# Splitting the score matmuls around half of W1, and moving one of two attention copies from VectorE to ScalarE in 16 steps

## The chip, the cores and the metric

The kernel runs on one core of a Trainium2 chip. The metric is the device time of one execution in microseconds (us). The kernel before took 3307.64 us, the median of three runs (3303.78 to 3307.83).

A core has five engines that run side by side and wait for each other by semaphores: TensorE (PE; PEld is its weight load), VectorE (DVE), ScalarE (ACT), GpSimd (POOL), and SyncE (SP), which only issues DMAs here. Matmul results land in PSUM; everything else stands in SBUF. In this kernel each engine has its own written-out list of instructions, in an order fixed by hand.

## The reference

`x` is 2 sequences of 1024 rows of 128 numbers, all float32. A stack of six layers (attention, then a feed-forward network) is applied, then a recurrence, then the same stack again:

```
x = x + 0.5 * stack(layernorm(x))
x = x + recurrence(layernorm(x))
x = x + 0.5 * stack(layernorm(x))

stack: six times
    x = attn_layer(shift_tokens(x), Wqkv[i], q_scale[i], k_scale[i], Wo[i]) + x
    x = ffn_layer(shift_tokens(x), ln_g[i], ln_b[i], W1[i], b1[i], W2[i], b2[i]) + x

attn_layer: qkv = x @ Wqkv; 16 heads of 64
    q, k = l2norm(q) * qs, l2norm(k) * ksc, both rotated by position
    each window of 32 rows sees itself and the window before, masked by position
    p = softmax(8 * q @ k.T);  out = (p @ v) @ Wo

ffn_layer: xn = (x - mean) / sqrt(var + 1e-5) * g + b
    a, gate = split(xn @ W1 + b1, 2)
    return a * gelu(gate) @ W2 + b2

recurrence: h = x @ w_in.T + b_in
    s[t] = sigmoid(a) * s[t-1] + b * h[t];  return s @ w_out.T + b_out
```

`shift_tokens` takes the second 64 columns from the row before.

## The kernel before

Rows go in tiles of 128 (`P`): 16 tiles, 12 layers, so 192 tiles of work (`T`). A software pipeline runs over them: in step `s` each engine does the stages of several tiles, tile `s - lag` for the lags `L_X` to `L_F2` (0 to 6). All 198 steps are written out one behind the other, and the function `step` of each engine's block says in which order a step's pieces stand in that engine's list. Nothing reorders them later: an engine takes its list in order, and a wait holds everything behind it.

One step of TensorE, in its order: the first two projections of q and k (`project`, L484; c=1, then c=0), transposes of the rotated q (`transpose_rot`, L495), `attend` (p times v, L539), two more projections, transposes of k, the output projection Wo (L594), transposes of p (L602), the transpose of the normalised row (L607), W2 (L622), the two `values` (L490), the transpose of the layer's input (L639), `hidden` for the gate and for a (W1, L503; a=1 is the gate, a=0 the other half), two mask matmuls (L519) that put the mask into PSUM, and 64 score matmuls on top of it (`scores`, L527). The scores use tiles of 64 rows by 32 columns of the array, all the rest its full rows. A float32 matmul stands in the trace as two and a transpose as one, so it shows 128 for the 64 scores and 12 for W1's six.

What stands around the change on the other engines:

- ScalarE: the squares of the projections (L673), exp (L686), copies of q, k and o out of PSUM, xn (L715), half of p's copy (L722), xnT (L727), the two copies of v (`values`, L677, `va`), a table load and the gelu (L740), and three small copies (L747, L748, L750) that make the next tile's input `xsT`. The projection waits for the last of them.
- VectorE: rotations (L861, L867), reductions, a chain of small instructions for the inverse root that ends in `rn` (L848) and works in the PSUM tile `sps`, the other half of p's copy (L992), `middle`, hT (L1001, which needs the gelu and W1's a=0 half), the scores' maximum (L1008) and their difference (L1011).
- TensorE's masks write `sps` and so wait for `rn` (semaphore `v_rs`); hT waits for `p_f[0]`, the a=0 half of W1; `project` c=0 waits for hT (`v_h`), c=1 for the gelu and both for `xsT` (`a_xT`).

p's transposes stand in PSUM (`tps`), 128 partitions by 1024. The two halves of 64 partitions are copied to `pT`, one by ScalarE (`a_pT`), one by VectorE with neighbouring windows exchanged (`v_pT`); `attend` waits for both.

The recurrence lies between layers 6 and 7. Its stages are spread over the same steps by `k.mid(lag)`, which gives a tile's number in 16 steps and None elsewhere; VectorE's part, with the scan, is `middle` (L875 to L916). `M_IN` is the lag of the stage with the scan.

## Time and profile before

| | us |
|---|---|
| median of three runs | 3307.64 |
| profiled execution | 3302.78 |
| its span, first to last instruction | 3301.0 |
| TensorE busy | 3177.7 |
| VectorE busy | 2994.8 |
| ScalarE busy | 2543.2 |
| GpSimd busy | 2229.6 |

Busy time is that of instructions that compute. TensorE's matmuls overlap and their ends are modelled, so its share is high wherever it has work at all; what counts is where it stands still and what for. The share of an engine over the whole span mixes the ordinary steps with those of the recurrence, so the rows below are by stretch. "Idle before" is the time that an engine stood still ahead of an instruction, with the engine that ended it; "issue" means that nothing in the profile ended it.

### The profile page before, as it was taken

The numbers are of one execution on the slowest core, as the hardware profiler recorded it, in microseconds if no ns is written. First come the engines' busy times: TensorE is split into PE (matmuls) and PEld (weight loads), VectorE is DVE, ScalarE is ACT, GpSimd is POOL, SyncE is SP. The second block draws the span as 40 slices with busy tenths as digits, with TensorE's granted clock in tenths as the row PEclk, the third lists the DMA queues.
The fourth block names the chain that finished last, engine by engine and source line by source line (L and its number), as shares of the span: only waits on it lengthen the run. The fifth ranks groups of instructions, "written<-read, shape, count | busy, mean of one in ns | idle before, by whom it ended". The sixth has DMA issues, their size and how long they took to land. (4 is left out here: it accounts for less than half of the span.)

```text
span 3301.0 us, 125954 instructions
## 1 busy us (share of the span) xinstructions
PE 3177.7 (96%) x50984; PEld 2377.1 (72%) x51176; DVE 2994.8 (91%) x7143; ACT 2543.2 (77%) x4144; POOL 2229.6 (68%) x1454
## 2 busy tenths in 40 slices
PE   7999999999999999999889999999999999999998
PEld 3777777777777777776667777777777777777776
DVE  7999999999899999999999998899999999999995
ACT  3877878777787777777667777788777777887775
POOL 6666666666666666667777766666666666666663
PEclk9999999999999999999999999999999999999999
DMA  4111111111111111111111111111111111111111
GB/s 124 44 48 44 48 45 48 45 48 44 47 45 48 45 48 45 47 44 39 37 37 47 45 48 45 40 48 46 45 44 48 45 48 45 48 45 48 47 52 38
DMA packets 134996, 155.84 MB, mean 47 GB/s; under 512 B 75539, under 2 KB 108439, under 8 KB 134423
## 3 DMA queue, kind: packets, MB, share of 16 engines
q1 hardware_dynamic: 129815, 144.42, 15.9%
q8 instruction: 413, 6.77, 0.9%
q10 hardware_dynamic: 4608, 3.34, 0.4%
q14 instruction: 160, 1.31, 0.1%
HBM read 33.38 MB, written 1.05 MB: 10 GB/s over the span
## 5 line engine op out<-in xcount | busy, mean ns | idle before, releaser
L1084 POOL TENSOR_TENSOR rot<-rot,swp 128x1024 f32<-128x1024 f32 x384 | 907.2, 2363 | 132.5 <-DVE rot L867 132.5
L484 PE MATMUL proj<-wq,xsT 128*128 128x512 f32 x1536 | 773.4, 622 | 55.9 <-DVE hT L1001 22.4
L673 ACT ACTIVATE sq<-proj 128x512 f32<-128x512 f32 x768 | 437.6, 596 | 400.6 <-PE proj L484 387.3
L1093 POOL TENSOR_TENSOR rot<-rot,rn 128x1024 f32<-128x1024 f32 x384 | 724.6, 1910 | 0.0
L1074 POOL TENSOR_TENSOR rt<-rt,half 128x1 f32<-128x1 f32 x192 | 105.8, 551 | 743.1 <-DVE rt L937 743.1
L861 DVE TENSOR_TENSOR swp<-proj,tab 128x512 f32<-128x512 f32 x768 | 522.0, 680 | 9.4 <-ACT sq L673 5.1
L867 DVE TENSOR_TENSOR rot<-proj,tab 128x512 f32<-128x512 f32 x768 | 518.9, 676 | 1.7 <-PE tps L495 1.6
L495 PEld LDWEIGHTS tps<-idf,rot 128*128 128x128 f32 x3072 | 362.6, 141 | 207.1 <-issue 205.1
L1078 POOL TENSOR_TENSOR prob<-prob,rr 128x1024 f32<-128x1024 f32 x192 | 365.8, 1905 | 174.7 <-DVE rr L949 174.7
L484 PEld LDWEIGHTS proj<-wq,xsT 128*128 128x128 f32 x1536 | 257.5, 189 | 293.0 <-issue 138.1
L495 PE MATMUL tps<-idf,rot 128*128 128x128 f32 x3072 | 402.0, 274 | 3.5 <-POOL rot L1093 1.9
L594 PE MATMUL ops<-wo,oT 128*128 128x128 f32 x3072 | 376.3, 276 | 4.0 <-ACT oT L695 4.0
L539 PE MATMUL ops<-pT,vb 128*64 128x64 f32 x6144 | 379.3, 225 | 0.0
L490 PE MATMUL proj<-wq,xsT 128*128 128x512 f32 x768 | 369.5, 601 | 3.5 <-DVE rot L867 3.3
L539 PE MATMUL ops<-pT,va 128*64 128x64 f32 x6144 | 369.6, 222 | 0.0
L594 PEld LDWEIGHTS ops<-wo,oT 128*128 128x128 f32 x3072 | 359.8, 193 | 4.3 <-issue 4.2
L527 PEld LDWEIGHTS sps<-kT,qT 64*32 64x32 f32 x24576 | 258.4, 105 | 121.5 <-issue 121.1
L722 ACT COPY pT<-tps 64x1024 f32<-64x1024 f32 x192 | 193.2, 1006 | 187.3 <-PE tps L602 187.3
L1001 DVE SCALAR_TENSOR_TENSOR hT<-proj,cols,fg 114x128 f32<-114x128 f32 (+1 forms) x576 | 166.8, 345 | 187.4 <-issue 179.1
L539 PEld LDWEIGHTS ops<-pT,vb 128*64 128x64 f32 x6144 | 311.6, 138 | 32.9 <-issue 32.6
L527 PE MATMUL sps<-kT,qT 64*32 64x64 f32 x24576 | 296.2, 225 | 33.3 <-issue 33.2
L503 PEld LDWEIGHTS proj<-xnT,w 128*114 128x114 f32 (+1 forms) x2304 | 273.5, 178 | 73.7 <-issue 67.9
(104 smaller groups left out, 6164.6 us busy)
## 6 DMA issues: line engine op xcount, KB each, us to landing
vb<-va SPq DMA_DIRECT2D x192, 384.0 KB, 3.5
vb<-va SPq DMA_DIRECT2D x192, 128.0 KB, 3.6
wq<-in_L_ffn_Wqkv SPq DMA_DIRECT2D x95, 192.0 KB, 3.4
xs<-Z SPq DMA_DIRECT2D x192, 32.0 KB
wo<-in_L_ffn_Wo SPq DMA_DIRECT2D x94, 64.0 KB, 2.8
xs<-Z SPq DMA_DIRECT2D x192, 28.0 KB
xs<-Z SPq DMA_DIRECT2D x192, 3.8 KB
xs<-Z SPq DMA_DIRECT2D x192, 0.2 KB
```

Source lines behind the costliest of these rows:

```text
L484: mm(proj[:, c % 2, :], xsT[:, k.parity(L_QKV), 0:P], wq2[:, bass.ds(w + c * 512, 512)], start=True, stop=True).then_inc(p_qkv[c], 1)
L490: mm(proj[:, c, :], xsT[:, k.parity(L_S), 0:P], wq2[:, bass.ds(w + (4 + c) * 512, 512)], start=True, stop=True).then_inc(p_v[c], 1)
L495: last = tr(tps[:, p, :], rot[:, g * INNER + p * P:g * INNER + (p + 1) * P], idf[:, :])
L527: last = mm(sps[to:to + WIN, ty, p * 64:(p + 1) * 64], qT[rows, p, w * WIN:(w + 1) * WIN], kT[rows, p, at:at + 2 * WIN], start=False, stop ...
L539: last = mm(o4[hp * DH:(hp + 1) * DH, :, g, :], v, pT[:, 2 * p + g, hp, :, :].rearrange("p t i -> p (t i)"), start=True, stop=True, skip_g ...
L594: last = mm(ops[:, 0, 0:P], oT[:, p, :], wo[:, bass.ds(w + p * P, P)], start=(p == 0), stop=(p == PAIRS - 1))
L673: fn(sq[:, c * 512:(c + 1) * 512], proj[:, c % 2, :], ACT.Square).then_inc(a_sq[c], 1)
L861: v.tensor_tensor(halves(swp[:, c * 512:(c + 1) * 512]), swapped, tab[:, bass.ds(po + (2 * g + 1) * POS * DH, DH)] .rearrange("p (a d) -> ...
L867: v.tensor_tensor(heads(rot[:, c * 512:(c + 1) * 512]), heads(src), tab[:, bass.ds(po + 2 * g * POS * DH, DH)].unsqueeze(1) .to_broadcast( ...
L1078: g_.tensor_tensor(pr, pr, rr[:, :].unsqueeze(2).to_broadcast([P, HEADS, 2 * WIN]), ALU.mult).then_inc(g_nrm, 1)
L1084: g_.tensor_tensor(r, r, swp[:, g * INNER:(g + 1) * INNER], ALU.add).then_inc(g_add[g], 1)
L1093: g_.tensor_tensor(r, r, rn[:, g * HEADS:(g + 1) * HEADS].unsqueeze(2) .to_broadcast([P, HEADS, DH]), ALU.mult).then_inc(g_nm[g], 1)
```

## The change

`scores` is cut into `masks` and two calls of `scores`, each for four of eight head pairs. In a step of TensorE W1's gate half comes first, then the masks, the first four pairs, W1's a=0 half, and the last four pairs. W1's a=0 half keeps its wait for the second copy of v (`a_v[0]`); the masks keep theirs.

In the 16 steps in which `k.mid(M_IN)` is a tile, ScalarE makes both of p's copies, first the exchanged one, and VectorE makes none. `attend`'s wait on `v_pT` counts only the copies that VectorE still makes.

```diff
+        def copy_p(copy, t):
+            rows = slice(t * DH, (t + 1) * DH)
+            src = tps[rows, :, :]
+            swapped = bass.AP(src.tensor, src.offset + t * WIN,
+                              [list(src.ap[0]), [2 * WIN, 2 * PAIRS], [(1 - 2 * t) * WIN, 2], [1, WIN]])
+            return copy(pT[rows, :, :, t, :], swapped)
...
-            def scores(k):
+            def masks(k):
                 first = k.off("first", L_S, lambda u: ((POS - 1 - u % POS) // (POS - 1)) * 512)
-                par = k.parity(L_S)
                 for ty in range(2):
                     m = mask[:, bass.ds(first, 512)] if ty == 0 else mask[:, 0:512]
                     mm(sps[:, ty, :], idb[:, :], m, start=True, stop=False, skip_group_check=True)
-                for p in range(PAIRS):
+
+            def scores(k, pairs):
+                par = k.parity(L_S)
+                for p in pairs:
...
-                last.then_inc(p_S, 1)
+                return last
...
-                    k.wait(v_pT, L_AV)
+                    u = k.tile(L_AV)
+                    pe.wait_ge(v_pT, u + 1 - min(max(u + L_SM - (N - TILES + M_IN) + 1, 0), TILES))
...
-                    for a in (1, 0):
-                        k.wait(a_v[a], L_S)
-                        hidden(k, a)
+                    k.wait(a_v[1], L_S)
+                    hidden(k, 1)
...
-                    scores(k)
+                    masks(k)
+                    scores(k, range(PAIRS // 2))
+                if k.on(L_F):
+                    k.wait(a_v[0], L_S)
+                    hidden(k, 0)
+                if k.on(L_S):
+                    scores(k, range(PAIRS // 2, PAIRS)).then_inc(p_S, 1)
...
-                    cp(pT[0:DH, :, :, 0, :], tps[0:DH, :, :].rearrange("p c (g h i) -> p (c g) h i", g=2, i=WIN)).then_inc(a_pT, 1)
+                    if k.mid(M_IN) is not None:
+                        copy_p(cp, 1)
+                    copy_p(cp, 0).then_inc(a_pT, 1)
...
-                if k.on(L_SM):
+                if k.on(L_SM) and k.mid(M_IN) is None:
...
-                    src = tps[DH:P, :, :]
-                    swapped = bass.AP(src.tensor, src.offset + WIN,
-                                      [list(src.ap[0]), [2 * WIN, 2 * PAIRS], [-WIN, 2], [1, WIN]])
-                    v.tensor_copy(pT[DH:P, :, :, 1, :], swapped).then_inc(v_pT, 1)
+                    copy_p(v.tensor_copy, 1).then_inc(v_pT, 1)
```

On TensorE, from the transpose of the layer's input to the next step's projection, a step before has (ops and tiles as the kernel names them, then the output's size and how many):

```order
L639 MATMUL ops<-idf,Z 128x128
L503 MATMUL proj<-xnT,w 114x128 x2
L503 MATMUL proj<-xnT,w 113x128
L503 MATMUL proj<-xnT,w 114x128 x2
L503 MATMUL proj<-xnT,w 113x128
L519 MATMUL sps<-mask,idb 128x512 x2
L527 MATMUL sps<-kT,qT 32x64 x64
L484 MATMUL proj<-wq,xsT 128x512 x2
```

The same place in the changed kernel, whose line numbers are 7 to 10 higher (L510 is W1, L525 the masks, L536 the scores, L491 the projection):

```order
L649 MATMUL ops<-idf,Z 128x128
L510 MATMUL proj<-xnT,w 114x128 x2
L510 MATMUL proj<-xnT,w 113x128
L525 MATMUL sps<-mask,idb 128x512 x2
L536 MATMUL sps<-kT,qT 32x64 x32
L510 MATMUL proj<-xnT,w 114x128 x2
L510 MATMUL proj<-xnT,w 113x128
L536 MATMUL sps<-kT,qT 32x64 x32
L491 MATMUL proj<-wq,xsT 128x512 x2
```

W1's second half has moved behind the masks and the first 32 scores; the count of matmuls is the same.

On ScalarE, around p's copy in a step of the scan, before:

```order
L711 COPY kT<-tps 128x8x128
L715 ACTIVATE xn<-xs,nb,rt 128x128
L722 COPY pT<-tps 64x32x32
L727 ACTIVATE xnT<-sps,cols 128x128
L677 COPY va<-proj 128x512 x2
L740 ACT_TABLE_LOAD
```

The same place now (L320 is the new helper `copy_p`):

```order
L726 COPY kT<-tps 128x8x128
L730 ACTIVATE xn<-xs,nb,rt 128x128
L320 COPY pT<-tps 64x32x32 x2
L744 ACTIVATE xnT<-sps,cols 128x128
L692 COPY va<-proj 128x512 x2
L757 ACT_TABLE_LOAD
```

There are two copies where one was, ahead of xnT, the copies of v and the gelu; on VectorE its copy (L992), which stood between rn and `middle`, is gone in these steps.

## Rows read from the trace of the kernel before

**Rows 1.** The page's first part: busy us, share of the span, instructions.

```profile
PE 3177.7 (96%) x50984; PEld 2377.1 (72%) x51176; DVE 2994.8 (91%) x7143; ACT 2543.2 (77%) x4144; POOL 2229.6 (68%) x1454
```

**Rows 2.** Busy time by stretch: stretch, its us, each engine's busy (instructions), clock, DMA.

```profile
1124.45:1222.83 98.38, 97.40 (x1592) 73.42 (x1597) 90.69 (x216) 79.39 (x129) 67.57 (x43) 1.00 0.17 46
1526.75:1763.64 236.89, 211.83 (x3243) 157.16 (x3253) 231.57 (x549) 162.38 (x271) 171.43 (x142) 0.97 0.14 39
1763.64:1833.43 69.79, 68.89 (x1079) 50.55 (x1082) 68.79 (x170) 53.71 (x89) 53.92 (x43) 1.00 0.16 44
```

**Rows 3.** The same stretches, the scores' maximum (L1008) alone: one a step.

```profile
1124.45:1222.83 98.38, 7.29 (x6) 1.00 0.17 46
1526.75:1763.64 236.89, 14.57 (x12) 0.97 0.14 39
1763.64:1833.43 69.79, 4.86 (x4) 1.00 0.16 44
```

**Rows 4.** Timeline of an ordinary step: start, us, engine, line, operation [idle before].

```profile
1024.06 0.59 ACT L677 COPY va<-proj 128x512 f32<-128x512 f32 x1 [0.35 <-PE proj L490]
...
1024.80 1.60 PE L503 MATMUL proj<-xnT,w 128*114 128x128 f32 x12
...
1025.35 0.19 DVE L848 SCALAR_TENSOR_TENSOR rn<-rt,sps 128x32 f32<-128x32 f32 x1
...
1026.45 0.38 PE L519 MATMUL sps<-mask,idb 128*128 128x512 bf16 x1
...
1026.74 0.88 ACT L740 ACTIVATE fg<-proj,cols 114x128 f32<-114x128 f32 x3
...
1026.76 1.48 PE L527 MATMUL sps<-kT,qT 64*32 64x64 f32 x128
...
1027.73 0.87 DVE L1001 SCALAR_TENSOR_TENSOR hT<-proj,cols,fg 114x128 f32<-114x128 f32 x3 [0.93 <-issue]
...
1028.05 0.20 ACT L750 ACTIVATE xsT<-xsT 64x1 f32<-64x1 f32 x1
...
1028.35 1.95 PE L484 MATMUL proj<-wq,xsT 128*128 128x512 f32 x4
...
1030.14 1.04 PE L495 MATMUL tps<-idf,rot 128*128 128x128 f32 x8
...
1041.60 0.19 DVE L848 SCALAR_TENSOR_TENSOR rn<-rt,sps 128x32 f32<-128x32 f32 x1
```

**Rows 5.** Timeline of a step with a stall in the scores.

```profile
1108.85 1.45 PE L527 MATMUL sps<-kT,qT 64*32 64x64 f32 x125
...
1110.14 0.20 ACT L750 ACTIVATE xsT<-xsT 64x1 f32<-64x1 f32 x1
...
1111.42 0.30 PE L527 MATMUL sps<-kT,qT 64*32 64x64 f32 x3 [1.12 <-issue]
...
1111.66 1.98 PE L484 MATMUL proj<-wq,xsT 128*128 128x512 f32 x4
```

**Rows 6.** Waits: engine, line waited, for whom: us in total, times, longest.

```profile
DVE mx L1008 <- PE sps L527: 34.2, 34, 2.7
...
PE sps L527 <- issue: 33.2, 35, 1.5
```

**Rows 7.** Timeline of a step of the scan.

```profile
1642.23 1.01 ACT L722 COPY pT<-tps 64x1024 f32<-64x1024 f32 x1 [1.09 <-PE tps L602]
...
1645.66 1.23 DVE L992 COPY pT<-tps 64x1024 f32<-64x1024 f32 x1
...
1651.04 0.87 DVE L1001 SCALAR_TENSOR_TENSOR hT<-proj,cols,fg 114x128 f32<-114x128 f32 x3
...
1651.96 1.13 PE L484 MATMUL proj<-wq,xsT 128*128 128x512 f32 x2 [2.18 <-DVE hT L1001]
```

**Rows 8.** The granted clock in one scan step (a stretch), and transposes in it (timeline).

```profile
1534.26:1537.67 3.41, 3.41 (x30) 2.56 (x29) 3.26 (x6) 2.61 (x3) 0.00 (x0) 0.50 0.00 0
...
1534.78 1.91 PE L495 MATMUL tps<-idf,rot 128*128 128x128 f32 x8
```

## The prediction, made before the changed kernel was run

> **What bounds the kernel now.** I read the page's first part, then the stretches by stage, then two steps in order of time, one ordinary and one with a stall, then the waits. The page has TensorE busy for 96% and VectorE for 91% [rows 1], which leaves open which of them sets the end. By stage it is clear. Six ordinary steps take 98.38 us, 16.40 each, with TensorE busy for 97.40 of them and VectorE for 90.69, 15.1 a step [rows 2, 3]. In the scan's steps twelve take 236.89 us, 19.74 each, with VectorE busy for 231.57, 19.3 a step, and TensorE for 211.83; the next four take 69.79, 17.45 each, with VectorE at 68.79 [rows 2, 3]. So there are two kernels here: some 172 steps that go at TensorE's pace, and 16 that go at VectorE's.
>
> In the ordinary step the reader is to see three engines that meet within 0.2 us of each other [rows 4]. ScalarE ends the copy of the shifted column (L750) at 1028.05 + 0.20 = 1028.25, and the next projection (L484) starts at 1028.35: it has waited for that copy. VectorE's hT (L1001) starts at 1027.73, right behind the gelu's end at 1026.74 + 0.88 = 1027.62. And VectorE's last step of the inverse root (rn, L848) ends at 1025.35 + 0.19 = 1025.54, 0.7 ahead of the first of two masks (the recorded one, at 1026.45, is the second).
>
> In the stalled step 125 score matmuls go out from 1108.85, and the last 3 come at 1111.42, after 1.12 us in which TensorE waits for nothing that the profile shows [rows 5]. There are 35 such waits, and VectorE's maximum waits behind them 34 times, 34.2 us in all, 1.0 each [rows 6]. In this step the projection starts at 1111.66, long after its copy (1110.14 + 0.20), so here it did not wait for ScalarE. It starts 0.06 before the modelled end of the last scores (1111.42 + 0.30 = 1111.72); in the ordinary step it starts 0.11 after theirs (1026.76 + 1.48 = 1028.24). The difference, 0.17 us, is TensorE's slack in an ordinary step [rows 4, 5].
>
> **The change, part by part: the scores.** No matmul is added or removed. W1's first half in order, masks, 64 of 128 score matmuls, W1's second half, the other 64. Three things cost or pay.
>
> First, TensorE's own path. Going from full-array masks to the scores' small tiles takes 1026.76 − 1026.45 = 0.31 where a mask streams in 0.21 (1.65 from W1's start to the second mask, less twelve W1 matmuls at 0.12), so 0.10 is the way in. The way out I take from the stalled step: the 3 late matmuls start within some 0.08 and the projection 0.24 after the first, so about 0.16 [rows 5]. The new order has one more way in and one more way out: 0.26. It saves W1's second entry (about 0.06: twelve matmuls take 1.60, two halves of six at a steady 0.11 and 0.27 for the last leave 0.06 for each entry), and two bursts of 64 take about 0.61 each instead of one of 1.27 (1.48 less the last matmul's own 0.21). Sum: +0.26 − 0.06 − 0.05 = +0.15 to +0.18, against a slack of 0.17. So TensorE alone gives 0 to +0.02 a step.
>
> Second, a new loop. The masks stand 0.72 earlier, where rn has only just ended, and W1's second half ends later, so hT waits for it and no longer for the gelu. From rn's end: 0.10 to the first mask (L750's end to L484 above), 0.52 for both masks and the way in, 0.61 for half the scores, 0.16 out, 0.61 to the start of the last W1 matmul, 0.27 for it and 0.10 to hT (the gelu's 0.11): 2.37. From hT VectorE needs 14.06 until the next rn ends (1027.73 to 1041.60 + 0.19), with no pause to lose [rows 4]. The loop is 16.43 against 16.40. Behind the masks, which now can wait for rn, stand on TensorE the scores and W1's second half; for the latter VectorE waits. That is a loop that was not closed before.
>
> I take +0.05 a step for both together, 172 × 0.05 = +8.6 us. Bounds: 0 (ScalarE's chain to the projection, which no edit touches in these steps, holds 16.40) and +0.25, if both switches take the whole 0.31 of the mask's row.
>
> The Trainium skill (TensorEngine Tiling (Array Packing), Key Properties) says that a change of tiling mode drains the array, which speaks against cutting one burst in two. The rows agree, with 0.10 in and about 0.16 out.
>
> Third, the stalls. What ends a stall is not on any compute engine, so I ask what moves it. In the stalled step the late matmuls come 2.57 us after the burst's start [rows 5], and the wait ahead of the masks is the last place at which TensorE's queue stood. The new order has that wait at the same moment (rn, where W1's second half waited for ScalarE's second copy before), and the same instructions plus W1's six behind it. If the missing instructions are asked for when that wait falls, they come at the same moment, and only what now lies between, the 0.16 of the switches, is taken off: 35 × 0.16 = −5.6 us. Bounds: 0, and all of it, 33.2 [rows 6].
>
> **The scan's 16 steps.** VectorE loses one copy of 1.23 us, ScalarE gets one more of 1.01 [rows 7]. In the twelve long steps VectorE is busy for 98%, so −1.23 each: −14.7. What hides ScalarE's extra 1.01: the projection waits 2.18 for hT in such a step, hT starts at 1651.04, and gelu, pushed at most 1.01, would be done by about 1649 (in the ordinary step it ends 2.1 behind rn, which here ends at 1645.6) [rows 4, 7]. After it late is again VectorE. In the last four steps the excess over 16.40 is only 1.05. There ScalarE's chain binds next: its 1.01 less the 0.35 for which the first va copy sat idle [rows 4] leaves +0.65, so 17.05 instead of 17.45: −1.6. Sum −16.3. Bounds: 0 (rival 3) and −24. The lower end has the clock in it: in these steps, where TensorE stands still for hT, the granted clock fell to 0.50 (1.2 of 2.4 GHz) for 3.41 us, and there the eight transposes took 1.91 instead of 1.04 [rows 4, 8]. The mean of 0.97 over 236.89 us is 0.03 × 236.89 / 0.5 = 14 us at half clock, some four such falls [rows 2]; if shorter waits kept them away, each would give back 0.9 in the transposes and perhaps as much again in the work behind them, 4 × 1.8 = 7 in all.
>
> **Sum.** The profiled execution took 3302.78 (span 3301.0). 3302.8 + 8.6 − 5.6 − 16.3 = 3289.5. The three timed runs lie at 3303.78 to 3307.83, median 3307.64, up to 4.9 above it; with a little of that I say 3291.
>
> **Rivals.**
> 1. The second burst no longer outruns what brings the instructions. For it: the stall is 1.1 and comes in the last 3 of 128 matmuls; W1's half in between holds TensorE for 0.72 with six matmuls. If the request goes out by the place in the stream and not by the wait, most of a stall goes: −31 instead of −5.6, so 3302.8 + 8.6 − 31 − 16.3 = 3264, with the same allowance 3266. Against it: the burst begins 0.6 earlier behind the same wait. No row here shows the request.
> 2. Slower. The two switches, or the loop rn, masks, W1, hT, cost 0.25 a step and not 0.05. Then 172 × 0.25 = +43, less 5.6 and 16.3: 3302.8 + 21 = 3324. For it: the loop has no slack at all by the sum above, and one late wait in it is paid in every step. Against it: 0.16 out is measured where nothing else held the projection. It decides from 0.17 a step on (0.17 × 172 = 29, more than both gains and the measurement's limit).
> 3. The scan gives nothing. ScalarE in those steps becomes the bound, since xnT, both va copies, the table load and gelu all stand behind the second copy. Then 3302.8 + 8.6 − 5.6 = 3306, no change. For it: ScalarE's chain already sets the ordinary step. Against it: 2.18 of waiting for hT.
> 4. The split does what it says and the stalls only move to W1's second half or the projection: this is my forecast's third term at 0, 3295.
>
> **How the numbers follow.** A measurement of this kernel tells about 0.2%, 6.6 us, from no change. Forecast with rival 4: 0.58, its own range 3278 to 3304, of which 0.48 counts as faster and 0.10 as no change. Rival 1: 0.15, faster. Rival 3: 0.14, no change but for 0.01 faster. Rival 2: 0.13, slower. Faster 0.64, within 0.13 + 0.10 = 0.23, slower 0.13. The range runs halfway into rivals 1 and 2: 3268 to 3316.
>
> **What would show it.** An ordinary step of 16.40 to 16.50 with two score groups of about 0.6, W1's second half between them, and hT's start 2.3 to 2.4 behind rn's end: term one right. At 16.6 or more rival 2 holds, and the row to look at is the idle time ahead of the masks (for rn) and ahead of the projection. About 35 waits of the scores on nothing, 0.9 each: term three right; under 10 of them, or a few tenths each, is rival 1. The scan's twelve steps at about 18.4 with VectorE still near 98%: term four right; at 19 or more with ScalarE ahead of hT, rival 3. The prediction is wrong if the ordinary step is shorter than 16.36, since then ScalarE's chain is not what I take it for.

## The result, and the profile after

The changed kernel takes 3294.28 us (median of 8 runs, 3291.28 to 3300.99), the one before 3306.76 in the same comparison. The ratio is 0.9967, with a 95% interval of 0.9956 to 0.9978: 0.33% faster. Medians here are of all runs and ratios of fast runs alone; one run of the kernel before (3941.55) and one of split_only (3967.45) were slow. 3291 was forecast, in 3268 to 3316. The sum came out, but three of its terms did not: the ordinary step grew more than forecast, the scan gave nearly twice as much, and the stalls gave nothing that can be seen.

The page of the changed kernel, its first part (busy us, share of the span, instructions):

```profile
PE 3224.8 (98%) x51176; PEld 2387.8 (73%) x51176; DVE 2967.2 (90%) x7127; ACT 2554.6 (78%) x4160; POOL 2228.1 (68%) x1454
```

Its stretches, to be laid beside [rows 2]: six ordinary steps, twelve steps of the scan, the last four (stretch, its us, busy us of TensorE, its weight loads, VectorE, ScalarE and GpSimd, granted clock, DMA share, GB/s):

```profile
1243.64:1342.78 99.14, 99.14 (x1598) 74.01 (x1597) 90.63 (x216) 79.31 (x129) 67.60 (x43) 1.00 0.17 46
1530.34:1740.55 210.21, 208.74 (x3254) 154.25 (x3253) 207.17 (x537) 172.37 (x283) 171.38 (x142) 1.00 0.16 44
1740.55:1809.02 68.47, 68.30 (x1083) 51.34 (x1081) 62.27 (x168) 56.28 (x92) 54.10 (x43) 1.00 0.16 45
```

An ordinary step is 99.14 / 6 = 16.52 us instead of 16.40. The sixteen steps of the scan take 210.21 + 68.47 = 278.68 instead of 236.89 + 69.79 = 306.68, so 28.0 less. The span fell by 3301.0 − 3289.5 = 11.5: +3.6 up to the scan (it begins at 1530.34 instead of 1526.75), −28.0 in it, +12.9 behind it.

One ordinary step of the changed kernel in order of time, beside [rows 4] (start, us, engine, line, operation, idle before it):

```profile
1176.72 0.88 PE L510 MATMUL proj<-xnT,w 128*114 128x128 f32 x6
...
1177.03 0.19 DVE L865 SCALAR_TENSOR_TENSOR rn<-rt,sps 128x32 f32<-128x32 f32 x1
...
1177.33 0.21 PEld L525 LDWEIGHTS sps<-mask,idb 128*128 128x128 bf16 x2
...
1177.44 0.59 PE L525 MATMUL sps<-mask,idb 128*128 128x512 bf16 x2
...
1177.97 0.86 PE L536 MATMUL sps<-kT,qT 64*32 64x64 f32 x64
...
1178.67 0.88 ACT L757 ACTIVATE fg<-proj,cols 114x128 f32<-114x128 f32 x3
...
1178.76 0.91 PE L510 MATMUL proj<-xnT,w 128*114 128x128 f32 x6
...
1179.60 0.86 PE L536 MATMUL sps<-kT,qT 64*32 64x64 f32 x64
...
1179.70 0.87 DVE L1015 SCALAR_TENSOR_TENSOR hT<-proj,cols,fg 114x128 f32<-114x128 f32 x3 [1.23 <-PE proj L510]
...
1180.49 1.22 DVE L1022 TENSOR_REDUCE mx<-sps 128x16 f32<-128x1024 f32 x1
...
1193.60 0.19 DVE L865 SCALAR_TENSOR_TENSOR rn<-rt,sps 128x32 f32<-128x32 f32 x1
```

The reader is to see that gelu is done at 1178.67 + 0.88 = 1179.55, and that hT now starts 0.15 behind it and only 0.03 behind the modelled end of W1's second half (1178.76 + 0.91 = 1179.67): it waits for W1. In the list of waits (engine, line waited, for whom: us in all, times, longest) hT stands still for 208.3 us in 176 steps:

```profile
DVE hT L1015 <- PE proj L510: 208.3, 176, 3.0
...
DVE mx L1022 <- PE sps L536: 36.1, 45, 2.9
...
PE sps L536 <- issue: 25.7, 46, 1.8
```

The name in hT's row proves little, as the same name stands there where gelu ends last (179.8 us in 165 steps of one_burst, below); the times decide. The maximum waited 34.2 us for stalled scores before and 36.1 now [rows 6]. TensorE's own waits there are more and shorter.

In the scan more went than the copy of [rows 7]. Three groups of VectorE's instructions in the twelve steps of the kernel before (line, engine, operation, count | busy us, mean ns | idle before):

```profile
L902 DVE TENSOR_TENSOR_SCAN ys<-siga,ys,mbh 128x128 f32<-128x128 f32 x10 | 17.2, 1721 | 0.0
L889 DVE SCALAR_TENSOR_TENSOR xb<-Z,xb 128x128 f32<-128x128 f32 x12 | 15.2, 1268 | 0.0
L992 DVE COPY pT<-tps 64x1024 f32<-64x1024 f32 x12 | 14.7, 1228 | 0.4
```

The same in the changed kernel, which has no copy there:

```profile
L919 DVE TENSOR_TENSOR_SCAN ys<-siga,ys,mbh 128x128 f32<-128x128 f32 x10 | 21.4, 2136 | 0.0
L906 DVE SCALAR_TENSOR_TENSOR xb<-Z,xb 128x128 f32<-128x128 f32 x12 | 4.4, 370 | 0.0
```

The copy took its 14.7 us along, as forecast. But 0.5 Z + xb fell from 1268 to 370 ns on the same data, 10.8 us in twelve steps, while ten of the twelve scans grew from 1721 to 2136 ns. Nothing in the diff touches either.

### The profile page after: what moved, and what is told of

Its sections match the earlier page's. It is cut to its first block and busy times, and to the rows that moved or that the text cites. A ratio compares the mean times of both kernels' runs of the same rounds, so it can differ in the third digit from the quotient of the medians.

```text
span 3289.5 us, 126130 instructions
## 1 busy us (share of the span) xinstructions
PE 3224.8 (98%) x51176; PEld 2387.8 (73%) x51176; DVE 2967.2 (90%) x7127; ACT 2554.6 (78%) x4160; POOL 2228.1 (68%) x1454
## 5 line engine op out<-in xcount | busy, mean ns | idle before, releaser
L491 PE MATMUL proj<-wq,xsT 128*128 128x512 f32 x1536 | 772.0, 624 | 15.0 <-DVE rot L884 11.2
L491 PEld LDWEIGHTS proj<-wq,xsT 128*128 128x128 f32 x1536 | 259.4, 190 | 240.5 <-issue 136.4
L536 PEld LDWEIGHTS sps<-kT,qT 64*32 64x32 f32 x24576 | 270.9, 105 | 139.5 <-issue 114.6
L536 PE MATMUL sps<-kT,qT 64*32 64x64 f32 x24576 | 340.3, 224 | 25.7 <-issue 25.7
L1015 DVE SCALAR_TENSOR_TENSOR hT<-proj,cols,fg 114x128 f32<-114x128 f32 (+1 forms) x576 | 166.7, 345 | 209.8 <-PE proj L510 208.3
L320 ACT COPY pT<-tps 64x1024 f32<-64x1024 f32 x208 | 209.1, 1006 | 185.9 <-PE tps L612 185.8
L510 PE MATMUL proj<-xnT,w 128*114 128x128 f32 (+1 forms) x2304 | 343.9, 286 | 1.3 <-ACT xnT L744 0.7
L510 PEld LDWEIGHTS proj<-xnT,w 128*114 128x114 f32 (+1 forms) x2304 | 273.7, 178 | 90.4 <-issue 71.0
```

The costliest lines, as they stand in the source:

```text
L491: mm(proj[:, c % 2, :], xsT[:, k.parity(L_QKV), 0:P], wq2[:, bass.ds(w + c * 512, 512)], start=True, stop=True).then_inc(p_qkv[c], 1)
L510: last = mm(proj[0:rows, a, c * P:(c + 1) * P], w1[:, at + a * FH + c * FC:at + a * FH + c * FC + rows], xnT[:, :], start=True, stop=True, ...
L536: last = mm(sps[to:to + WIN, ty, p * 64:(p + 1) * 64], qT[rows, p, w * WIN:(w + 1) * WIN], kT[rows, p, at:at + 2 * WIN], start=False, stop ...
```

## The experiments

Four questions: what each half of the change is worth, what sets the ordinary step, why two instructions of VectorE changed their length, and what the stalls hang on. Each kernel was compared with the kernel before on the same chip at the same time. "Step" is a sixth of six ordinary steps without a stall, "twelve" the scan's twelve long steps.

| kernel | median us | ratio to before, 95% | step | twelve |
|---|---|---|---|---|
| before | 3306.76 | | 16.40 | 236.89 |
| the changed kernel | 3294.28 | 0.9967 (0.9956 to 0.9978) | 16.52 | 210.21 |
| split_only | 3322.98 | 1.0056 (1.0041 to 1.0070) | 16.56 | 235.95 |
| copies_only | 3279.12 | 0.9925 (0.9912 to 0.9939) | 16.40 | 209.98 |
| one_burst | 3275.04 | 0.9910 (0.9895 to 0.9925) | 16.40 | 210.12 |
| bursts_2_6 | 3284.71 | 0.9935 (0.9921 to 0.9950) | 16.43 | 210.19 |
| three_bursts | 3382.81 | 1.0227 (1.0211 to 1.0243) | 17.12 | 211.22 |
| carry_first | 3303.37 | 0.9984 (0.9975 to 0.9992) | 16.57 | 210.18 |
| xb_first | 3300.01 | 0.9989 (0.9980 to 0.9998) | 16.39 | 236.35 |
| scan_early | 3275.05 | 0.9900 (0.9886 to 0.9913) | 16.40 | 204.46 |
| tables_early | 3262.71 | 0.9863 (0.9849 to 0.9876) | 16.23 | 212.26 |
| best | 3260.47 | 0.9860 (0.9839 to 0.9880) | 16.25 | 210.22 |
| best2 | 3253.06 | 0.9826 (0.9813 to 0.9840) | 16.24 | 204.94 |

### The two halves apart

split_only takes the scores' split and leaves the copies as they were before. Its main lines, against the changed kernel (VectorE's copy and `attend`'s wait go back too):

```diff
-                    if k.mid(M_IN) is not None:
-                        copy_p(cp, 1)
-                    copy_p(cp, 0).then_inc(a_pT, 1)
+                    cp(pT[0:DH, :, :, 0, :], tps[0:DH, :, :].rearrange("p c (g h i) -> p (c g) h i", g=2, i=WIN)).then_inc(a_pT, 1)
...
-                if k.on(L_SM) and k.mid(M_IN) is None:
+                if k.on(L_SM):
```

> Only the scores are split around W1's second half; p's two copies stay as before (ScalarE and VectorE, one each, in every step). Theory A (TensorE pays for two more changes between its wide and its narrow tiles): the ordinary step is 16.52 to 16.54 us instead of 16.40, the waits of about 1 us within the scores stay near 33 us in all, and some 165 steps by 0.125 make about +20 us, less a few for the steps that have such a wait: 3318 to 3330 us. Rival B (the split is what gained, by hiding the waits and by keeping the clock up in the scan): not slower than before, 3295 to 3307 us. Rival C (the longer ordinary step of the changed kernel comes with the copies, not with the split): ordinary step 16.40 here, about 3305 us.

Theory A: 3322.98, 0.56% slower, six ordinary steps in 99.36, a little over the 16.54 a step that it allowed. copies_only is the other half, with all of W1 and then one burst:

```diff
-                    k.wait(a_v[1], L_S)
-                    hidden(k, 1)
+                    for a in (1, 0):
+                        k.wait(a_v[a], L_S)
+                        hidden(k, a)
...
-                    scores(k, range(PAIRS // 2))
-                if k.on(L_F):
-                    k.wait(a_v[0], L_S)
-                    hidden(k, 0)
-                if k.on(L_S):
-                    scores(k, range(PAIRS // 2, PAIRS)).then_inc(p_S, 1)
+                    scores(k, range(PAIRS)).then_inc(p_S, 1)
```

> Only the copies are changed: ScalarE makes both in the scan's 16 steps; the scores run in one burst behind all of W1. Theory A: ordinary step 16.40 us, scan's 16 steps 277 to 281 us instead of 306.7, so about -27 us: 3277 to 3282 us, ahead of the changed kernel by 11 to 16 us. Rival B (the copy alone leaves VectorE, 1.23 us in twelve steps and less in four): -16 us, 3289 to 3292 us. Rival C (the scan's gain needs the split too): within 5 us of before, over 3300 us.

Theory A again: 3279.12, and 209.98 us in the twelve steps. First split_only's stretch of the scan, then that of copies_only:

```profile
1536.21:1772.16 235.95, 213.60 (x3242) 156.97 (x3253) 231.24 (x549) 162.30 (x271) 171.38 (x142) 0.98 0.14 39
```

```profile
1528.03:1738.01 209.98, 204.54 (x3241) 152.75 (x3253) 207.21 (x537) 172.51 (x283) 171.63 (x142) 1.00 0.16 44
```

The gain is the copies', the split costs. The granted clock of 1.00 came with the copies too: split_only still has 0.98 in the scan.

### What sets the ordinary step

one_burst puts W1's second half between the masks and the scores:

```diff
                     masks(k)
-                    scores(k, range(PAIRS // 2))
                 if k.on(L_F):
                     k.wait(a_v[0], L_S)
                     hidden(k, 0)
                 if k.on(L_S):
-                    scores(k, range(PAIRS // 2, PAIRS)).then_inc(p_S, 1)
+                    scores(k, range(PAIRS)).then_inc(p_S, 1)
```

> The changed kernel with W1's second half between the masks and the scores: W1's first half, masks, W1's second half, scores in one burst. The number of changes between wide and narrow tiles is that of before, while W1's second half still stands behind the masks. Theory A (the changes cost): ordinary step 16.38 to 16.42 us as before, scan as in the changed kernel, in all 3275 to 3283 us. Rival B (the cost is W1's late second half, on which VectorE's product with gelu waits, whatever stands between): ordinary step over 16.50 us, 3288 to 3296 us.

16.40, theory A by its number. Its projection shows the wait for ScalarE's copy by name, in the timeline:

```profile
1126.44 1.95 PE L491 MATMUL proj<-wq,xsT 128*128 128x512 f32 x4 [0.17 <-ACT xsT L766]
```

But the run does not tell the two apart as I thought: W1's second half stands later than before here too, and still ends ahead of gelu. So I went the other way, with a third burst on the changed kernel (`hidden` takes a third argument, the parts of W1's half to do):

```diff
-                    scores(k, range(PAIRS // 2))
+                    scores(k, range(3))
                 if k.on(L_F):
                     k.wait(a_v[0], L_S)
-                    hidden(k, 0)
+                    hidden(k, 0, range(1))
                 if k.on(L_S):
-                    scores(k, range(PAIRS // 2, PAIRS)).then_inc(p_S, 1)
+                    scores(k, range(3, 6))
+                if k.on(L_F):
+                    hidden(k, 0, range(1, 3))
+                if k.on(L_S):
+                    scores(k, range(6, PAIRS)).then_inc(p_S, 1)
```

> The changed kernel with the scores in three bursts instead of two: 3 pairs of heads, a third of W1's second half, 3 pairs, two thirds, 2 pairs. Theory A (each further burst costs TensorE 0.29 us, the way into the narrow tiles and out again; in the changed kernel 0.17 of it lay in TensorE's wait for ScalarE's copy of xsT, which is used up now): ordinary step 16.78 to 16.85 us, +0.29 us in some 165 steps, 3333 to 3343 us. Rival B (the cost came from W1's second half being late, not from the number of bursts): ordinary step 16.50 to 16.60 us, 3288 to 3302 us.

Both fall: 17.12 a step, +0.60 and not +0.29. What I had overlooked is that the last of W1 now stands behind six pairs of heads and not four, and hT behind it. With that in mind, bursts_2_6 keeps two bursts and moves W1's second half two pairs forward (the two calls of `scores` take `range(2)` and `range(2, PAIRS)`):

> The changed kernel with the scores divided 2 and 6 pairs of heads instead of 4 and 4; W1's second half, and with it the product hT, comes two pairs (0.39 us) earlier, while the number of bursts and of changes between wide and narrow tiles stays two. Theory A (VectorE is busy without a gap from the maximum to rn, 13.29 us, so the step is that plus the time from rn to the maximum, and the split cost because W1's second half came 0.13 us later than gelu): hT waits for gelu again, 2.32 us behind rn, ordinary step 16.39 to 16.45 us, scan as in the changed kernel, 3274 to 3283 us. Rival B (the two further changes of tile, TensorE's own time, are what the step pays): ordinary step 16.50 to 16.55 us, 3288 to 3295 us.

The step is 16.43, theory A; the total of 3284.71 lies 2 us over its range, still 10 below the changed kernel's. The number of bursts and of changes of tile is the changed kernel's, and three quarters of its cost is gone, 0.09 of 0.12. VectorE's three instructions in one step of it:

```profile
1357.26 0.19 DVE L865 SCALAR_TENSOR_TENSOR rn<-rt,sps 128x32 f32<-128x32 f32 x1
...
1359.77 0.87 DVE L1015 SCALAR_TENSOR_TENSOR hT<-proj,cols,fg 114x128 f32<-114x128 f32 x3 [1.07 <-PE proj L510]
1360.56 1.22 DVE L1022 TENSOR_REDUCE mx<-sps 128x16 f32<-128x1024 f32 x1
```

hT starts 1359.77 − 1357.45 = 2.32 behind rn's end, in the changed kernel's step above 1179.70 − 1177.22 = 2.48. The same distances as means over the ordinary steps without a stall (115 to 135 steps of each trace):

| kernel | rn's end to hT | rn's end to the maximum | the maximum to the next rn's end |
|---|---|---|---|
| tables_early | 1.50 | 2.92 | 13.35 |
| before | 2.33 | 3.12 | 13.33 |
| one_burst | 2.33 | 3.12 | 13.31 |
| bursts_2_6 | 2.35 | 3.15 | 13.32 |
| the changed kernel | 2.43 | 3.22 | 13.33 |
| carry_first | 2.51 | 3.30 | 13.31 |
| three_bursts | 3.08 | 3.87 | 13.30 |

The last column is the same in all: from the maximum on VectorE works until rn with hardly a pause (0.17 to 0.19 us in all, in a step of the kernel before, the changed kernel and tables_early). What a change does to the step is what it does between rn and the maximum.

That leaves the claim on which the prediction's first term stood, that ScalarE's last copy of xsT holds the projection and with it the step. carry_first takes one_burst and moves that copy:

```diff
+                if k.on(L_X):
+                    k.wait(p_v[0], L_X + 2)
+                    hf, par = P // 2, k.parity(L_X)
+                    k.wait(a_xT, L_X + 1)
+                    fn(xsT[hf:P, par, 0:1], xsT[hf:P, 1 - par, P:P + 1], ACT.Copy,
+                       scale=0.0 if k.tile(L_X) % POS == 0 else 1.0)
                 if k.on(L_F):
                     k.wait(p_f[1], L_F)
...
-                    cp(xsT[hf:P, par, 1:P + 1], ops[hf:P, 0, P:2 * P])
-                    k.wait(a_xT, L_X + 1)
-                    fn(xsT[hf:P, par, 0:1], xsT[hf:P, 1 - par, P:P + 1], ACT.Copy,
-                       scale=0.0 if k.tile(L_X) % POS == 0 else 1.0).then_inc(a_xT, 1)
+                    cp(xsT[hf:P, par, 1:P + 1], ops[hf:P, 0, P:2 * P]).then_inc(a_xT, 1)
```

> One burst again, with ScalarE's last small copy of xsT (64x1, one column from the tile before, 0.20 us) moved from behind the two large copies to ahead of gelu. Theory A (in the ordinary step of the kernel before the projection waits for that copy, with TensorE free 0.15 to 0.2 us earlier): the projection's weights load 3.46 to 3.52 us behind the transposition of Z instead of 3.67, ordinary step 16.20 to 16.30 us, 3243 to 3262 us. Rival B (the loop that sets the step goes through gelu, its product with W1's second half and VectorE, and leaves the projection out): projection earlier, but ordinary step 16.36 to 16.40 us, within 5 us of one burst (3270 to 3280 us).

Neither: 16.57, slower than one_burst by 0.17. The moved 0.20 us stands in ScalarE's list behind the copies of v, so it pushes the table load and gelu, and the copies of xsT end no earlier than before. hT comes 0.18 later (2.51 for 2.33), and the step grows by as much. As a test of the copy it failed, since the projection did not move; as a measurement it says that gelu's time is paid one for one.

tables_early moves gelu the other way, again on one_burst. Two dummy activations of one column let ScalarE load its two tables elsewhere:

```diff
             def step(k):
+                if k.on(L_SM):
+                    fn(dum[:, 0:1], idf[:, 0:1], ACT.Exp)
                 if k.on(L_QKV):
                     k.wait(v_red[0], L_QKV + 1)
...
+                if k.on(L_F):
+                    fn(dum[:, 1:2], idf[:, 0:1], ACT.Gelu)
                 if k.on(L_SM):
 
                     k.wait(p_pT, L_SM)
```

> One burst again, with two one-column dummy activations on ScalarE, Exp at the start of a step and Gelu ahead of the copy of p, so that the two function tables (1.28 us each) load where ScalarE waits, and not directly ahead of the exponential and of gelu. Theory A (gelu's table stands on the path that sets the ordinary step: copy of v, table, gelu, then hT on VectorE and xsT for the projection): gelu starts about 1 us earlier, TensorE's scores become what the projection and the maximum wait for, ordinary step 16.10 to 16.25 us, 3230 to 3255 us. Rival B (ScalarE's wait ahead of the copy of p, 0.97 us, is too short for a table and a dummy, and copy of p, xnT and the copies of v come later by as much): ordinary step 16.35 to 16.50 us, 3268 to 3292 us.

Theory A by its step, 16.23; the total of 3262.71 lies 8 us over its range, and the twelve steps take 2.1 us more than one_burst's. An ordinary step in order of time:

```profile
1230.01 0.88 ACT L761 ACTIVATE fg<-proj,cols 114x128 f32<-114x128 f32 x3 [0.41 <-PE proj L511]
...
1230.98 1.48 PE L537 MATMUL sps<-kT,qT 64*32 64x64 f32 x128
...
1231.09 0.87 DVE L1019 SCALAR_TENSOR_TENSOR hT<-proj,cols,fg 114x128 f32<-114x128 f32 x3 [0.37 <-PE proj L511]
...
1232.51 1.23 DVE L1026 TENSOR_REDUCE mx<-sps 128x16 f32<-128x1024 f32 x1 [0.55 <-PE sps L537]
```

hT is done at 1231.96, and now the maximum waits 0.55 for the end of the scores. TensorE holds the step here, for the first time in this series.

### Two instructions that wait for GpSimd

Before the change, 0.5 Z + xb came behind VectorE's copy; in the changed kernel it comes 1.2 us sooner. xb_first does only that, on the kernel before: the block of `M_X` in `middle` (L886 to L890) moves ahead of the copy.

> The kernel before, with one VectorE instruction of the scan's steps (0.5 Z + xb, 128x128) moved from behind VectorE's copy of p to ahead of it, so that it runs before GpSimd's multiplication of rot by rn begins; the copy stays on VectorE and runs 0.4 us later. Theory A (that instruction takes 1.27 instead of 0.37 us because it reads SBUF twice beside GpSimd's multiplication): 0.35 to 0.45 us here, about -0.9 us in each of twelve to sixteen steps, -9 to -14 us: 3292 to 3298 us. Rival B (the port is shared and what comes behind pays instead): the instruction shortens, but copy or scan grow by as much, 3302 to 3307 us. Rival C (its length has another cause, the copy ahead of it or the data): it stays at 1.2 us or more, no change.

Rival B, with the median 2 us under its range: the instruction shortens to 869 ns, the scan grows from 1721 to 2104, and the twelve steps, here as a stretch, keep their length:

```profile
1523.81:1760.16 236.35, 213.43 (x3243) 157.82 (x3254) 230.43 (x552) 162.25 (x271) 171.81 (x142) 0.96 0.14 39
```

The mechanism stands in the timelines of VectorE and GpSimd. In a scan step of the kernel before:

```profile
1647.45 1.25 DVE L889 SCALAR_TENSOR_TENSOR xb<-Z,xb 128x128 f32<-128x128 f32 x1
...
1649.02 1.72 DVE L902 TENSOR_TENSOR_SCAN ys<-siga,ys,mbh 128x128 f32<-128x128 f32 x1
...
1646.64 3.82 POOL L1093 TENSOR_TENSOR rot<-rot,rn 128x1024 f32<-128x1024 f32 x2
```

In the changed kernel:

```profile
1618.23 0.35 DVE L906 SCALAR_TENSOR_TENSOR xb<-Z,xb 128x128 f32<-128x128 f32 x1
...
1618.91 2.13 DVE L919 TENSOR_TENSOR_SCAN ys<-siga,ys,mbh 128x128 f32<-128x128 f32 x1
...
1616.08 2.36 POOL L1098 TENSOR_TENSOR rot<-rot,swp 128x1024 f32<-128x1024 f32 x1 [0.65 <-DVE rot L884]
1618.40 0.50 POOL L1072 TENSOR_TENSOR tab<-rope,scl 128x128 f32<-128x128 f32 x1
1618.86 3.88 POOL L1107 TENSOR_TENSOR rot<-rot,rn 128x1024 f32<-128x1024 f32 x2
```

Look at the ends. Before, the scan ends at 1650.74, 0.28 behind GpSimd's second multiplication (1646.64 + 3.82 = 1650.46). After, 0.5 Z + xb ends at 1618.58, 0.14 behind GpSimd's addition (1618.44). In each of the 16 steps of both traces, and of xb_first's, 0.5 Z + xb ends 0.14 to 0.16 behind the end of the GpSimd instruction that was under way when it was issued, and the scan 0.28 behind. Their length is the rest of that instruction. In the last 16 steps the same operation meets no GpSimd instruction, and there it takes 0.27 to 0.29.

The Trainium skill (SBUF — State Buffer, Who interferes with whom) states this as a rule: an instruction of VectorE with two inputs in SBUF and a GpSimd instruction that reads SBUF exclude each other, and the second to be issued waits for the whole of the first. The trace agrees where VectorE is the second, with the distances above; hT, the maximum and the Z additions, which take one input from PSUM, kept their lengths.

If so, the scan can be had for little by issuing it while GpSimd runs something short. scan_early takes one_burst and moves the scan ahead of the two `bn_stats`, so that it meets the table product of 0.50 us:

```diff
+                t = k.mid(M_IN)
+                if t is not None:
+                    k.wait_mid(m_bh, M_IN)
+                    v.tensor_tensor_scan(ys[:, t % 2, :], siga[:, :].to_broadcast([P, P]), mbh[:, :],
+                                         0.0 if t % POS == 0 else ys[:, 1 - t % 2, P - 1:P],
+                                         ALU.mult, ALU.add).then_inc(m_y, 1)
                 t = k.mid(M_ST)
                 if t is not None:
                     k.wait_mid(m_x1, M_ST)
                     v.bn_stats(mst[:, 0, :], xb[:, t, :]).then_inc(m_st, 1)
```

> The kernel with W1's second half between masks and scores (one burst), and in the scan's steps VectorE's scan moved ahead of the two instructions for mean and variance that stood between it and 0.5 Z + xb. Theory A (an instruction of VectorE that reads SBUF twice waits until the GpSimd instruction then under way has ended, and the scan itself takes 0.3 us): the scan now meets GpSimd's short table product (0.5 us) instead of the first multiplication by rn (1.9 us) and takes 0.6 to 0.8 instead of 2.14 us; VectorE falls by about 1.4 us a step to some 16 us, TensorE (17.1 us) becomes the bound, so -0.3 to -0.5 us in twelve steps: 3269 to 3273 us beside 3275 of one burst. Rival B (the scan is 2.1 us of VectorE's own work, a recurrence over 128 values): it stays at 2.1 us, no change. Rival C (the scan shortens, but the GpSimd multiplication that comes next starts later and TensorE waits for it): scan 0.7 us, step 17.5 us or more.

The scan's group in the twelve steps of it:

```profile
L910 DVE TENSOR_TENSOR_SCAN ys<-siga,ys,mbh 128x128 f32<-128x128 f32 x10 | 6.7, 671 | 0.0
```

671 ns instead of 2136, 204.46 in the twelve steps and TensorE busy for 200.89 of them: theory A in the scan. In the whole run the 5.7 us can't be told from one_burst (0.9900 beside 0.9910), and the median lies 2 us over theory A's range.

### The stalls

shift128 adds 32 small products, 128 instructions of TensorE, ahead of the first step of one_burst:

```diff
             idle(WARM)
+            for _ in range(32):
+                mm(ops[:, 1, 0:32], hT[:, 0, :], hT[:, 0, 0:32], start=True, stop=True, skip_group_check=True)
```

> One burst with 32 small matrix products (128 instructions of TensorE) added ahead of the first step, once, and nothing else. Theory A (the waits of about 1 us within the scores belong to places in TensorE's instruction stream, one every 256 instructions, and show only where such a place falls into the last third of the scores): the total stays at 35 to 50 us in 35 to 50 waits, but they fall into other steps, three to four steps away from those of one burst (there every seventh step: 11, 18, 25, 32, 39, 46, 53). Rival B (they belong to the time or to the layer, as a weight transfer would): the same steps, 11, 18, 25 and so on.

The stalled groups of scores, what is left of the 128 behind the stall and the wait ahead of it, one_burst first:

```profile
313.06 0.33 PE L536 MATMUL sps<-kT,qT 64*32 64x64 f32 x11 [0.80 <-issue]
...
428.81 0.33 PE L536 MATMUL sps<-kT,qT 64*32 64x64 f32 x12 [0.99 <-issue]
...
544.43 0.34 PE L536 MATMUL sps<-kT,qT 64*32 64x64 f32 x14 [0.74 <-issue]
```

Then shift128:

```profile
369.25 0.30 PE L536 MATMUL sps<-kT,qT 64*32 64x64 f32 x2 [0.90 <-issue]
...
485.79 0.30 PE L536 MATMUL sps<-kT,qT 64*32 64x64 f32 x4 [0.59 <-issue]
...
601.66 0.31 PE L536 MATMUL sps<-kT,qT 64*32 64x64 f32 x5 [1.05 <-issue]
```

Theory A: what stalled in the nineteenth step stalls in the twenty-second, and so on (at the nineteenth step shift128 runs 6.8 us late, and 369.25 − 6.8 − 313.06 = 49.4 us is three steps of 16.4). The waits stay, 46.8 us in 47 beside 41.1 in 42; shift128 ran once, in 3287.70, and nothing is read from that one time. These stalls come every seventh step, one or two matmuls earlier each time. Some come in two steps running, as here in one_burst:

```profile
776.38 0.35 PE L536 MATMUL sps<-kT,qT 64*32 64x64 f32 x17 [0.74 <-issue]
...
793.52 0.57 PE L536 MATMUL sps<-kT,qT 64*32 64x64 f32 x35 [0.98 <-issue]
```

From one step to the next the place comes 18 or 19 matmuls earlier in the burst, some 37 instructions, since a matmul with its load is two. Seven steps make 7 × 37 = 259, yet after seven steps a stall stands only some 3 instructions earlier: the places lie about 256 apart. A step of 549 TensorE instructions fits both (2 × 256 + 37, and 7 × 549 = 15 × 256 + 3); 549 is worked out from this spacing, the trace's 532 a step leave out waits and register instructions. It also fits the shift: 3 × 549 + 128 = 7 × 256 − 17, and the 11 matmuls left behind the first stall above have become 2, nine fewer. The Trainium skill (Runtime: NRT & Kernel Launch, Instruction fetch mechanics) has instructions come in blocks of 256, and the trace agrees with that number.

In the changed kernel the same places stall:

```profile
312.94 0.33 PE L536 MATMUL sps<-kT,qT 64*32 64x64 f32 x11 [0.27 <-issue]
...
429.31 0.33 PE L536 MATMUL sps<-kT,qT 64*32 64x64 f32 x12 [0.34 <-issue]
...
546.09 0.34 PE L536 MATMUL sps<-kT,qT 64*32 64x64 f32 x14 [0.55 <-issue]
```

The wait is shorter, 0.56 on average (25.7 in 46) for one_burst's 0.98, but the scores are not done sooner: the late matmuls start 3.56 us behind rn's end on average, in one_burst 3.62, in the kernel before 3.61. So the maximum is not served sooner: it waits for the scores 34.2, 38.2, 40.3 and 40.6 us with one burst (before, xb_first, copies_only, one_burst), 41.5, 36.1 and 43.4 with two (split_only, the changed kernel, bursts_2_6). Kernels with the same scores differ by as much.

### Together

best has one_burst, scan_early and tables_early in one:

> One burst, the scan ahead of the two statistics, and the two dummy activations that load ScalarE's tables early, together. Theory A (they act at different places: the first on the ordinary steps, the others on them or on the scan's twelve): -5 us of the scan beside the 3263 us that the tables alone gave, 3255 to 3261 us, ordinary step 16.24, scan step 17.0 to 17.3 us. Rival B (in the scan's steps ScalarE's two dummies, 0.2 us each, now sit on the path, and use up what the earlier scan gave): scan step 17.5 us, 3261 to 3267 us.

3260.47 lies in theory A's range, at its upper end, but the twelve steps at 210.22, 17.5 each, are rival B's: a scan step that pays for the dummies. best2 leaves them out in the scan's 16 steps (both conditions get `and k.mid(M_IN) is None`):

> The combination (one burst, the scan ahead of the two statistics, tables loaded early by two dummies) with the dummies left out in the scan's 16 steps alone. Theory A (there the dummies cost what the earlier scan had given: 17.39 us a step with them, 17.03 without): scan's 16 steps 273 to 276 us instead of 280.5, ordinary steps 16.24 us as with the dummies, ratio to before 0.983 to 0.9855, 3250 to 3258 us. Rival B (the longer scan steps come with the shorter ordinary step, not with the dummies in them): 280 us in the scan again, ratio 0.985 to 0.987.

Theory A: 204.94 in the twelve steps, 3253.06 us, with a ratio of 0.9826 just under its range. It beats the kernel before by 1.7% and the changed kernel by 1.4% (0.9826 / 0.9967 = 0.9859).

## Why the prediction was right and wrong

The total was 3 us off, by luck: two misses of 12 to 13 us cancel. Outside the scan the span grew by 3.6 + 12.9 = 16.5 us, where 8.6 − 5.6 = 3.0 was forecast; the scan gave 28.0 instead of 16.3. In the 16.5 the steps without a stall, some 130, have about 16 (0.12 each); a step with a stall took 17.4 us on average instead of 17.5, but there were more of them, 45 waits of the maximum instead of 34. The stalls gave nothing sure instead of 5.6.

- **What bounds.** That the ordinary step and the scan are two different kernels held, and the scan's long steps were VectorE's. For the ordinary step I read TensorE's pace and ScalarE's copy into three engines that meet within 0.2 us. The loop that decides is VectorE's: 13.3 us from the maximum to rn, and then what TensorE and ScalarE need until hT and the maximum. I had its length as 14.06 from hT on and used it in one term only.
- **TensorE's path (0 to +0.02).** One more way in and out of the narrow tiles is not what the step paid: bursts_2_6 has it and takes 16.43. The slack of 0.17, which I had as a difference of two steps, stands in one_burst's row as a wait for ScalarE.
- **The new loop (2.37 from rn to hT, 16.43 a step; +0.05 taken for both).** This is the step that failed in size. The loop was the right one, and the place was named. It measures 2.43 on average and 2.48 in the step shown: first mask 0.22 behind rn where I put 0.10 (a weights load of 0.11 stands ahead of it), scores 0.53 behind that (0.52), W1 0.79 behind (0.77), hT 0.94 behind (0.98). With 14.1 from hT to rn this gives 16.53, not 16.43. I had sized the first link by another pair of instructions; at no slack its 0.1 is paid in every step without a stall. Rival 2's point of decision, 0.17 a step, was nearly reached.
- **The stalls (−0.16 each).** That the missing instructions come at the same moment held, against rival 1: 45 waits of the maximum, 36.1 us, and late matmuls 3.6 us behind rn's end in both kernels. What failed is that a shorter wait of TensorE was counted as a gain: if the last scores come when they came before, the maximum gains nothing. The −5.6 can't be seen either, in traces whose waits differ by 6 us among kernels with the same scores.
- **The scan (−16.3, bounds 0 and −24).** The copies were right: −14.7 of VectorE's time in the twelve steps, −1.3 in the last four where −1.6 stood, and no sign of rival 3. What failed is the tacit step that VectorE's other instructions keep their length. 0.5 Z + xb lost 10.8 us, the scan gained 4.2 in ten steps and lost 1.0 in the other two, and VectorE's pauses fell from 5.3 to 3.0 us (236.89 − 231.57, 210.21 − 207.17). So the twelve steps fell by 26.7, and the sum left its own bounds; 2 us of this are not assigned. The row of 1268 ns, over four times what the instruction takes at the end of the program, was there to be read. The clock, which I had put into the lower bound, did go back to 1.00, but the twelve steps of xb_first (0.96) and split_only (0.98) are as long as before's (0.97): VectorE set their pace, whatever the clock.
- **What would show it.** The step came to 16.52, between the 16.50 I allowed and the 16.6 of rival 2. The scan's steps came to 17.52 and not 18.4.

Left open: whether the copy of xsT ever holds the step, since carry_first did not move the projection; and what brings a block of instructions so late only in the last third of the scores.

## What to carry to other kernels

Find the engine that works without a pause round the loop, and price a change by what it does to the one wait that this engine has; a load or a copy off that wait costs nothing, and 0.1 us on it is paid in every step. Before counting an instruction as constant, compare its length with the shortest of its kind in the same trace: one that takes four times as long may be waiting for something that the profile counts as busy, as here, and then a move of it, or of what stands ahead of it, can change it. A function table that loads directly ahead of a critical activation can be had where ScalarE waits anyway, by a dummy of one column.

## What the hardware showed that I had not expected

- 0.5 Z + xb, a VectorE instruction with both operands in SBUF, takes 0.27 to 0.29 us alone, and up to 1.78 beside GpSimd: it ends 0.14 to 0.16 (the scan 0.28) behind the end of the GpSimd instruction that it met. The profile shows all of it as busy.
- Stalls of about 1 us in bursts of small matmuls have their place in the instruction stream: 128 instructions more at the start moved them by three steps, though layers and transfers stayed in theirs. Of eleven traces each has its late matmuls 3.56 to 3.74 us behind rn's end on average, whether one is left of the burst or forty.
- A table load of 1.28 us ahead of gelu cost the ordinary step only 0.17 (16.40 to 16.23), since the end of the scores was close behind.
